# Weights and down pieces split in place in the ring, and the second norm's root inside tile 6's softplus

### What does this kernel compute?

```python
def layer1(x):                      # then layernorm(x + layer1(x))
    h = x + mamba2(rmsnorm(x, ln1_w), w_in, conv_w, conv_b, A_log, D, dt_bias, w_out)
    h2 = rmsnorm(h, ln2_w)
    return h + silu(h2 @ gate_w.T) * (h2 @ up_w.T) @ down_w.T      # inner size 1792

def layer2(x):                      # then layernorm(x + layer2(x))
    return silu(x @ W_gate.T) * (x @ W_up.T) @ W_down.T            # inner size 1376
```

### Which lines change?

Three of the four raw blocks of a unit's weights land in the half of a ring slot that later holds the low parts, and the fourth (`a21`) in a small buffer beside it. The sums are formed in that half, and the low parts overwrite their own source. Down pieces land in the same way at their own ring position, with eight semaphores instead of two buffers. A slot is loaded only once the matmuls on it are done, so units are loaded three ahead instead of five, and GpSimd takes the low parts of unit u + 2 and then the sums of u + 3, where it took the sums of u + 4 and then the low parts of u + 3. Four activation buffers replace three and are first loaded at the third unit from the end of a phase instead of the second. The last down pieces of a phase are split one by one during the first down steps. Buffers of at least 512 bytes start on multiples of 64 bytes. The Newton root of the second norm for the first half of the tokens runs between the steps of the softplus in tile 6, and the first two pairs are normalized earlier. Semaphore declarations and renamed buffers are cut from the diff.

```diff
+A_BUFS = 3
 STEP_BUFS = 3
+RAW_BUFS = 4
+DN_SEMS = 8
 PAIRS = CPF
...
     def sb(name, shape, dt=F32, at=None):
         if at is not None:
             return nc.alloc_sbuf_tensor_at(name, [P, *shape], dt, offset=at)
+        size = 4 * int(np.prod(shape))
+        if size >= 512:
+            place[0] = (place[0] + 63) // 64 * 64
         t = nc.alloc_sbuf_tensor_at(name, [P, *shape], dt, offset=place[0])
-        place[0] += (4 * int(np.prod(shape)) + 31) // 32 * 32
+        place[0] += (size + 31) // 32 * 32
         return t
...
-
-    place[0] = rest_at
-    w32 = [None] * W_BUFS
+    apart_at = place[0]
+    a21 = [sb(f"a21_{i}", [BW]) for i in range(A_BUFS)]
     xf = [sb(f"xf{i}", [DM]) for i in range(4)]
     x32 = sb("x32", [6, BW])
-    w32[2] = sb("w32_2", [8, BW])
+    assert place[0] <= nc.sbuf_usable_end, (place[0], nc.sbuf_usable_end)
+
+    place[0] = rest_at
+    res = [sb(f"res{i}", [DM]) for i in range(CPF)]
+    araw = [sb(f"araw{i}", [HALF]) for i in range(RAW_BUFS)]
...
-    w32[0] = sb("w32_0", [8, BW])
-    w32[1] = sb("w32_1", [8, BW])
-    d32 = [sb(f"d32_{i}", [DM]) for i in range(2)]
-    araw = [sb(f"araw{i}", [HALF]) for i in range(STEP_BUFS)]
     a_hi = [sb(f"a_hi{i}", [HALF], F32R) for i in range(STEP_BUFS)]
-    res = [sb(f"res{i}", [DM]) for i in range(CPF)]
-    assert place[0] <= nc.sbuf_usable_end, (place[0], nc.sbuf_usable_end)
+    assert place[0] <= apart_at, (place[0], apart_at)
...
-                if g < 2:
-                    sp.dma_start(early[g][:, 0:4, :], w_gu[weight_row(g)]).then_inc(early_in[g], 16)
-                elif g < UNITS:
-                    reached(sp, wt_lo, 4 * (g - W_BUFS + 1))
-                    sp.dma_start(w32[g % W_BUFS][:, 0:4, :], w_gu[weight_row(g)]).then_inc(w32_in[g % W_BUFS], 16)
-
-            def load_down(d):
-
-                reached(sp, down_lo, d - 1)
-                sp.dma_start(d32[d % 2][:], w_dn[weight_row(d)]).then_inc(d32_in[d % 2], 16)
+                ph = max(p for p in range(NPH) if U0[p] <= g)
+                s = slot_of(ph, g - U0[ph])
+                reached(sp, sums_ready, 4 * (g - A_BUFS + 1))
+                sp.dma_start(a21[g % A_BUFS][:], w_gu[weight_row(g)][:, 0, :]).then_inc(raw_w_in[g % SLOTS], 16)
+                sp.dma_start(slot_raw[s][:, 0:3, :], w_gu[weight_row(g)][:, 1:4, :]).then_inc(raw_w_in[g % SLOTS], 16)
+
+            def load_down(ph, f):
+
+                d = U0[ph] + f
+                reached(sp, down_hi, d - DN_SEMS + 1)
+                sp.dma_start(dn_raw[pos_of(ph, f)][:], w_dn[weight_row(d)]).then_inc(raw_dn_in[d % DN_SEMS], 16)
+
+            def load_downs(ph, freed):
+
+                for f in range(FS[ph]):
+                    if units_before(ph, f) == freed:
+                        load_down(ph, f)
             def load_pair(ph, j):
...
-            for g in range(2):
+            for g in range(3):
                 load_weights(g)
             for c in range(CPT):
...
                 mixer_slot(Tile(NT1 - 3), c)
-            for c in range(CPT):
-                mixer_slot(Tile(NT1 - 2), c, ahead=False)
-
-            sp.wait_ge(xbc_ready, CONV_G * NT1)
-            sp.wait_ge(halo_ready, NT1)
+            load_weights(3)
+            mixer_slot(Tile(NT1 - 2), 0, ahead=False)
             load_pair(0, 0)
             load_pair(0, 1)
+            mixer_slot(Tile(NT1 - 2), 1, ahead=False)
             mixer_slot(Tile(NT1 - 1), 0, ahead=False)
-            sp.wait_ge(yz_ready, NCH - CPT)
-            sp.wait_ge(cdec_ready, NCH - CPT)
-            sp.wait_ge(y_summed, NCH - CPT)
-            load_weights(2)
             load_pair(0, 2)
...
+                sp.wait_ge(xbc_ready, CONV_G * NT1)
+                sp.wait_ge(halo_ready, NT1)
                 sp.wait_ge(yz_ready, NCH)
                 sp.wait_ge(y_full, NCH)
                 sp.wait_ge(y_summed, NCH)
-                load_weights(3)
+                sp.wait_ge(cdec_ready, NCH)
                 sp.wait_ge(out_full, NCH)
-                load_weights(4)
...
+
+            def load_next(ph, v):
+
+                last = last_down(ph, v)
+                if last == FS[ph] - 1:
+                    sp.wait_ge(acc_full, CPF * (2 * ph + 2))
+                else:
+                    sp.wait_ge(step_done, step0(ph) + FS[ph] + last + 1 - (2 * ph + 1))
+                load_weights(U0[ph + 1] + v)
             for ph in range(NPH):
...
-                    if f < F - 3:
-                        if g + 5 < U0[ph] + F:
-                            load_weights(g + 5)
-                    if f == F - 4:
-                        load_down(g + 4 - F)
-                        load_down(g + 5 - F)
+                    if f == 0 and ph:
+                        for v in range(SLOTS):
+                            if last_down(ph - 1, v) + 2 >= FS[ph - 1]:
+                                load_next(ph - 1, v)
+                    if f and f + 3 < F:
+                        sp.wait_ge(gate1_full, g)
+                        load_weights(g + 3)
+                    if f >= F - 3:
+                        sp.wait_ge(gate1_full, g)
+                        load_downs(ph, f - (F - 4))
                     if ph and f == 4:
                         for c in range(CPF):
                             store_y(ph - 1, 1, c)
-                    if f >= F - 3:
-                        for d in range(F):
-                            if units_before(ph, d) == f - (F - 4) and d + 2 < F:
-                                load_down(U0[ph] + d + 2)
                     store_act(g)
...
-                    if f == F - 2:
-                        for n in range(STEP_BUFS):
+                    if f == F - 3:
+                        for n in range(RAW_BUFS):
                             load_act(ph, 0, n)
                 for s in range(2):
                     for f in range(F):
                         n = s * F + f
...
-                            if ph < NPH - 1:
-                                for v in range(3):
-                                    load_weights(U0[ph] + F + v)
-                        if n + STEP_BUFS < 2 * F:
-                            load_act(ph, (n + STEP_BUFS) // F, (n + STEP_BUFS) % F)
+                            sp.wait_ge(gate1_full, U0[ph] + F)
+                            load_downs(ph, 4)
+                        if n + RAW_BUFS < 2 * F:
+                            load_act(ph, (n + RAW_BUFS) // F, (n + RAW_BUFS) % F)
...
                         if s == 1 and ph < NPH - 1:
-                            for v in range(2):
+                            for v in range(SLOTS):
                                 if f == last_down(ph, v) + 2:
-                                    load_weights(U0[ph] + F + 3 + v)
+                                    load_next(ph, v)
             for c in range(CPF):
...
-                slot, src = slot_at(g), early[g] if g < 2 else w32[g % W_BUFS]
-                if g in (2, 3):
-                    act.wait_ge(wt_lo, 4 * (g - 1))
+                slot = slot_at(g)
                 act.wait_ge(sums_ready, 4 * (g + 1))
-                nc.scalar.activation(slot_hi[slot][:], src[:, 1:8, :].rearrange("p b (k m) -> p b k m", k=2),
+                nc.scalar.activation(slot_hi[slot][:], slot_raw[slot][:].rearrange("p b (k m) -> p b k m", k=2),
                                      ACT.Copy).then_inc(wt_hi, 1)
...
                 nc.scalar.activation(u2[g % 2][:], b1[:], ACT.Copy).then_inc(p1_copied, 1)
                 if ph == 0 and u < 2:
                     y_or_square(u)
-                if u + 3 < F:
-                    if u == 0 and ph:
-                        steps_before(act, step0(ph) - 1)
-                    if u >= 1:
-                        act.wait_ge(gate1_full, g)
-                    high_of_weights(g + 3)
-                else:
-                    act.wait_ge(gate1_full, g)
+                if u and u + 2 < F:
+                    high_of_weights(g + 2)
+                if u == 0 and ph:
+                    for v in range(2):
+                        if last_down(ph - 1, v) + 5 >= FS[ph - 1]:
+                            high_of_weights(g + v)
+                if u == F - 1:
+                    for n in range(2):
+                        high_of_act(ph, n)
+                act.wait_ge(gate0_full, g + 1)
+                reached(act, prod0_ready, g - 1)
+                nc.scalar.activation(sg[g % 2][:], b1[:], ACT.Silu).then_inc(silu0_done, 1)
+                act.wait_ge(gate1_ready, g + 1)
+                nc.scalar.activation(b4[:], b4[:], ACT.Silu).then_inc(silu1_done, 1)
+                if u == 0 and ph:
+                    high_of_weights(g + 2)
+                if u >= F - 3:
                     for f in range(F):
                         if units_before(ph, f) == u - (F - 4):
                             high_of_down(ph, f)
-                act.wait_ge(gate0_full, g + 1)
-                reached(act, prod0_ready, g - 1)
```

(140 more changed lines are left out.)

4 lines of the change are left out of this document (removed).

### Where does the old version spend its time?

The page is one execution under the profiler, slowest core; times in us unless marked ns, Lnnn a source line. Parts: engine busy times, 40 slices in busy tenths (PEclk is TensorE's granted clock), DMA queues, the critical chain, the costliest instruction groups (busy, mean ns, idle before and its releaser), DMA issues.

```text
span 1214.8 us, 15380 instructions
## 1 busy us (share of the span) xinstructions
PE 1069.2 (88%) x5074; PEld 871.0 (72%) x5074; DVE 772.4 (64%) x1401; ACT 468.2 (39%) x785; POOL 667.3 (55%) x633
## 2 busy tenths in 40 slices
PE   5898898879539999889999996999999798999896
PEld 4776776767328888667788885877888676888784
DVE  6888888799964654567376443654854383765454
ACT  4555565555333333333233333432333242333320
POOL 6453544557546884462678744527764534974200
PEclk9899999999869999889999998999999898999998
DMA  4201112110322433553325346351354523234523
GB/s 174 70 30 66 36 60 69 44 52 27 121 69 74 152 139 122 167 180 121 123 86 170 109 147 217 113 165 52 104 174 164 191 89 129 95 139 148 164 94 123
DMA packets 60837, 138.82 MB, mean 114 GB/s; under 512 B 6880, under 2 KB 6880, under 8 KB 60640
## 3 DMA queue, kind: packets, MB, share of 16 engines
q1 hardware_dynamic: 60768, 137.95, 33.4%
HBM read 94.93 MB, written 42.99 MB: 114 GB/s over the span
## 4 chain that ended last, share of the span: by engine, by line
PE 56%; DVE 18%; DMA 9%; issue 7%; POOL 4%; ACT 4%; SPq 1%; DVEq 0%; ACTq 0%
PE bank L731 31%; DVE acc L1241 5%; PE bank L789 5%; PE bank L790 5%; PE bank L791 5%; DMA d<-in_w_dn 4%; DMA araw<-act_scratch 3%; POOL dn_lo L1611 2%; PE bank L589 2%; PE bank L590 2%; PE bank L591 2%; DVE a_lo L1372 1%; POOL w L1589 1%; POOL slot_lo L1605 1%; PE bank L723 1%
## 5 line engine op out<-in xcount | busy, mean ns | idle before, releaser
L1605 POOL TENSOR_TENSOR slot_lo<-w,slot_hi 128x448 fp32r<-128x448 f32 x192 | 221.6, 1186 | 151.0 <-ACT slot_hi L958 151.0
L731 PE MATMUL bank<-hf_hi,slot_hi 128*128 128x512 f32 x700 | 273.3, 390 | 10.1 <-DVE hf_lo L1365 10.1
L731 PE MATMUL bank<-hf_lo,slot_hi 128*128 128x512 f32 x700 | 273.1, 390 | 0.0
L731 PE MATMUL bank<-hf_hi,slot_lo 128*128 128x512 f32 x700 | 272.8, 390 | 0.0
L789 PE MATMUL bank<-dn_hi,a_hi 128*128 128x512 f32 x400 | 168.1, 420 | 46.4 <-DVE a_lo L1372 43.6
L1372 DVE TENSOR_TENSOR a_lo<-araw,a_hi 128x512 fp32r<-128x512 f32 x100 | 98.9, 1001 | 136.5 <-ACT a_hi L1010 136.1
L790 PE MATMUL bank<-dn_lo,a_hi 128*128 128x512 f32 x400 | 164.8, 412 | 0.0
L791 PE MATMUL bank<-dn_hi,a_lo 128*128 128x512 f32 x400 | 163.9, 410 | 0.0
L731 PEld LDWEIGHTS bank<-hf_hi,slot_hi 128*128 128x128 f32 x700 | 131.8, 188 | 37.9 <-issue 10.4
L1589 POOL TENSOR_TENSOR w<-w 128x256 f32<-128x256 f32 x192 | 141.4, 759 | 21.4 <-DMA w<-in_w_gu 17.6
L731 PEld LDWEIGHTS bank<-hf_hi,slot_lo 128*128 128x128 f32 x700 | 131.8, 188 | 27.5
(11 more groups left out here) (160 smaller groups left out, 1792.8 us busy)
## 6 DMA issues: line engine op xcount, KB each, us to landing
act_scratch<-prod SPq DMA_DIRECT2D x50, 512.0 KB, 2.9
araw<-act_scratch SPq DMA_DIRECT2D x100, 256.0 KB, 2.9
w<-in_w_gu SPq DMA_DIRECT2D x48, 512.0 KB, 4.2
d<-in_w_dn SPq DMA_DIRECT2D x50, 256.0 KB, 2.9
xin<-in_x SPq DMA_DIRECT2D x16, 256.0 KB, 3.4
xres<-in_x SPq DMA_DIRECT2D x16, 256.0 KB, 2.6
h_scratch<-h1b SPq DMA_DIRECT2D x16, 256.0 KB, 2.4
xh_scratch<-xres SPq DMA_DIRECT2D x16, 256.0 KB, 2.0
```

The source lines that it names most:

```text
L731: mm = nc.tensor.matmul(psum[:], w[slot][:, wb, k, :], h[:, xb, k, :], start=start and k == 0 and i == 0, stop=k == 1 and i == 2, skip_gro ...
L1605: G.tensor_tensor(lo[:, part], w[:, part], hi[:, part].bitcast(F32), ALU.subtract).then_inc(wt_lo, 1)
```

### How long did it take before?

| | |
|---|---|
| median of 3 runs | 1217.29 us (1216.49 to 1217.94) |
| profiled execution, its own time | 1216.74 us |
| its span in the profile | 1214.8 us |
| mean granted TensorE clock | 0.955 |
| TensorE (PE) busy | 1069.2 us, 88% |
| VectorE (DVE) busy | 772.4 us, 64% |
| GpSimd (POOL) busy | 667.3 us, 55% |
| ScalarE (ACT) busy | 468.2 us, 39% |

### What was predicted before the run?

TensorE was taken to set the pace, with its idle time and the slow clock behind it to be won. 35 + 8 + 6 - 10 = 39 us saved gave 1178 us, range 1155 to 1206.

### What happened to the run time?

Run time went down by 3.4%.

The kernel takes 1176.93 us (median of 4 runs, 1170.55 to 1181.12) where it took 1217.34 us. The ratio is 0.966, with a 95% interval of 0.963 to 0.969. The profiled execution took 1181.12 us, and its span is 1179.4 us.

A forecast was written before the change was run, and what follows sets the result against it.

The forecast's parts named there:

- 35 us of waits: Down steps: of TensorE's 43.6 us of waits for a_lo, 35 us go as pieces land in the ring and activations load earlier.
- 8 us of slow clock: Down steps: by estimate 8 us of half-clocked matmuls behind the waits for a_lo go with them.
- 6 us at the end of the mixer: End of the mixer, where TensorE waits for xf: moving the root into the softplus is credited with 6 us.
- 10 us for weights prepared late: Units: 10 us charged for ScalarE waiting for sums and the last slots of a new phase loaded late.
- the transfer of 7.67 us: Down steps: one activation transfer holding the chain 7.67 us, cited with two staging buffers and activations asked for last.
- Four activation loads issued earlier: End of a phase: activation loads issued two units before the end, part of the 35 us of waits expected to go.
- The loop of sums, copy and low parts: Units: 9.5 us without slack; stretched to 10.8 us, 50 units lose 65 us, giving 1233 us; chance of slower 0.09.

### Why was the prediction right?

The forecast was 1178 us, faster, as a sum of 35 us of waits, 8 us of slow clock and 6 us at the end of the mixer, less 10 us for weights prepared late. The kernel takes 1176.93 us. The main cause of the gain: **TensorE no longer stands at the down steps. Its waits for a_lo (the low part of an activation piece, the last thing that a down step needs) fell from 43.6 to 4.5 us, because down pieces no longer come two at a time and weight loads no longer stand before the activations in SyncE's queue.** The first half of this the forecast named and a run isolated; the weight loads, and GpSimd's sums that moved with them, it did not name, and for their part the cause is argued from the traces and not shown by a run.

The direction and the total were right, the total in part by luck: two terms were too small, the clock's (13 us for 8) and the charge (16 us for 10), and they nearly cancel. The terms as measured, 39.1, 13, 5.5 and -16.3 us, make 41 us, while the span of the profiled execution fell by 35.4 us. Most of the rest is 4.0 us of waits for xf, which are new in the down steps of phase 0 and which the forecast did not have, and 2.6 us by which this execution was late in the mixer already.

**The waits at the down steps: right in size, 39.1 us for 35, and in part for another reason.** The forecast expected these waits to go because down pieces land in the ring and activations are asked for earlier. With eight staging buffers in place of two for down pieces in the kernel before, and nothing else, the waits before the first down step of each phase fell from 5.25, 5.17, 4.55 and 2.57 us to 0.81 us, and the kernel took 1199.29 us, some 18 us less than before. So where the pieces land is not what counts for that part; that up to eight are in flight is. The rest of the waits we read as a matter of weight loads and of the sums formed from them, and the transfer of 7.67 us that the forecast held up as a sign of the staging buffers is one of theirs: in the kernel before, three loads of 512 KB were issued at the first down step ahead of the fourth activation piece, and later ones held SyncE until a staging buffer was free (82.3 us in all). After the change SyncE asks for a slot's weights only once its down pieces are used. With the loads the sums moved too: in the kernel before, GpSimd forms twelve of them in a row at the first down step (9.8 us), and with the activation load put ahead of the weights ScalarE stood 7.06 us for what GpSimd does after them, and TensorE 3.5 us. After the change these sums come in the second sweep. No run moved the weight loads or these sums alone, so the way from the run with eight buffers to the change is read from the traces and not isolated: 17.1 us between the two spans (22.4 us between the medians), of which 29.4 us in the down steps and 5.2 us up to the first unit, less 17.7 us in the units. The eight buffers alone won 6.4 us in the down steps and the 14.3 us before them, so less than half of what the change won there (50.1 us) is isolated.

**Four activation loads issued earlier: credited, and worth little.** With three activation buffers and the later issue put back into the kernel after, it took 1181.08 us, 4.2 us more, and the waits for a_lo 9.3 us.

**That the new order of instructions would do it alone: refuted.** In the kernel before, the activation load put ahead of the last down pieces and the weights gave 1217.82 us, no gain; the change's later splits of down pieces, with two buffers, gave 1262.47 us. ScalarE works in order and met the late transfers elsewhere.

**Slow clock behind the waits: right in kind, too small, 13 us by estimate for 8.** Here is the down step after such a wait in phase 1, in the kernel before (TensorE's timeline).

```profile
742.27 0.80 PE L789 MATMUL bank<-dn_hi,a_hi 128*128 128x512 f32 x1 [5.17 <-DVE a_lo L1372]
742.86 0.63 PE L790 MATMUL bank<-dn_lo,a_hi 128*128 128x512 f32 x1
743.29 0.63 PE L791 MATMUL bank<-dn_hi,a_lo 128*128 128x512 f32 x1
...
747.13 0.44 PE L791 MATMUL bank<-dn_hi,a_lo 128*128 128x512 f32 x1
747.41 0.39 PE L789 MATMUL bank<-dn_hi,a_hi 128*128 128x512 f32 x1
747.64 0.40 PE L790 MATMUL bank<-dn_lo,a_hi 128*128 128x512 f32 x1
```

The first twelve matmuls start 0.43 us apart, at 1.2 GHz, and the next 0.23 us apart, at 2.4 GHz: 5.14 us where 2.8 would do, so a wait of 5.2 us costs 7.5. From the first unit to the last down matmul the kernel saved 32.4 us, of which 25.5 are TensorE's waits in sum (46.6 to 21.1 us), and 6.9 the clock and the rest. The units that became longer have some 6 us of slow clock of their own, so by estimate the gross gain of clock was about 13 us, against 8 forecast.

**The root in the softplus: right, 5.5 us for 6.** The forecast credited 6 us for moving the second norm's root, eleven small steps on VectorE, from the end of the mixer into the softplus of tile 6. From the same point of tile 6's end (the sum `h1b` before the softplus) to the first unit the stretch went from 75.1 to 69.5 us. That point itself was reached 2.6 us later in the profiled execution after, which is why the first unit starts only 2.9 us earlier; this is not the root's doing, as the eight kernels profiled here reach it at 288.6 to 291.7 us, those with the root moved and those without alike. The first unit starts at 359.4 to 362.0 us in the four with it moved and at 364.9 to 367.2 us in the other four. No run moved the root alone. The first two lines are from the kernel before, in the chain of waits; the next two from the timeline of VectorE after, in which the same operation stands between steps of the softplus.

```profile
314.22 1.20 DVE h_tmp L1153
315.44 0.98 DVE h_rstd L1155
```

```profile
297.20 0.98 DVE L1157 SCALAR_TENSOR_TENSOR h_rstd<-h_tmp,h_rstd 128x8 f32<-128x8 f32 x1
...
298.62 0.17 DVE L1157 SCALAR_TENSOR_TENSOR h_rstd<-h_tmp,h_rstd 128x8 f32<-128x8 f32 x1
```

Eight elements per partition take about 1 us while GpSimd works and 0.17 us from 298.2 to 300.7 us, when it is idle. So the ten steps of the root took 10.6 us where they stood and take 4.5 us where they are now. Even these cost nearly nothing: the softplus took 6.1 us alone (291.73 to 297.86 us, before) and takes 6.2 us with the root between its steps (294.44 to 300.68 us, after), where the forecast had VectorE losing something. The Trainium skill, "SBUF — State Buffer", section "SBUF: two separate sides", says that VectorE and GpSimd share a pair of ports as an exclusive lock, which a VectorE operation with two inputs in SBUF or a GpSimd operation holds for the whole instruction. The traces agree: in the kernel before, the long steps last about as long as one of GpSimd's operations beside them (steps of 1.05 us beside low parts of 1.10 us). VectorE then idles 5.53 us before `att`, and TensorE waits 6.9 us for y_lo_b, so the root's former place is not all won.

**The charge for weights: too small, 16.3 us for 10, and of its two reasons only the waiting for sums held in phases 1 to 3.** The forecast put it down to the last slots of a new phase, loaded late, and to ScalarE waiting for sums. The third unit of phases 1, 2 and 3 takes 13.8, 14.0 and 14.1 us and not 9.52, and the fourth and fifth of phase 0 11.0 us each. After the change, GpSimd in the first units of phase 1, then ScalarE in the second, then TensorE in the third (timelines):

```profile
606.43 4.50 POOL L1607 TENSOR_TENSOR slot_lo<-slot_raw,slot_hi 128x448 fp32r<-128x448 f32 x4 [7.30 <-ACT slot_hi L966]
```

```profile
606.25 0.59 ACT L1039 ACTIVATE u<-bank 128x512 f32<-128x512 f32 x1
613.85 1.70 ACT L966 ACTIVATE slot_hi<-slot_raw 128x1792 fp32r<-128x1792 f32 x1 [7.01 <-POOL slot_raw L1591]
615.46 0.58 ACT L1053 ACTIVATE sg<-bank 128x512 f32<-128x512 f32 x1
617.40 0.58 ACT L1055 ACTIVATE bank<-bank 128x512 f32<-128x512 f32 x1 [1.36 <-DVE bank L1465]
617.90 0.59 ACT L1039 ACTIVATE u<-bank 128x512 f32<-128x512 f32 x1
```

```profile
622.28 0.50 PE L741 MATMUL bank<-hf_hi,slot_hi 128*128 128x512 f32 x1 [2.08 <-DVE u L1450]
```

ScalarE waits 7.01 us for sums that GpSimd formed last, after 7.30 us of its own idle time; the next unit's `u` is late, and TensorE idles 2.08 us and runs slow behind it. With those sums formed in GpSimd's idle time, and nothing else changed, the kernel took 1165.72 us, and the three units took 9.5, 9.5 and 9.7 us. So in phases 1 to 3 the late loading cost nothing. In phase 0 a late load did cost: GpSimd waits 6.55 us for weights that SyncE asked for only at 390.17 us, 13 us after the first unit had ended, once a store of `xres`, which had waited for GpSimd, had landed:

```profile
394.51 0.74 POOL L1586 TENSOR_TENSOR slot_raw<-a,slot_raw 128x256 f32<-128x256 f32 x1 [6.55 <-DMA slot_raw<-in_w_gu]
```

**The loop of sums, copy and low parts, feared as the way to a slower kernel: it did not bind.** The forecast worked out 9.5 us for it and named its stretching to 10.8 us as the way to 1233 us. It takes 9.2 us (613.85 to 623.03, from one copy to the next), and TensorE's units later in the phase are 9.52 us, as before. Only behind a late start does it set the pace: in phase 0 the copies at 397.50, 406.68 and 415.86 us make up 0.3 us a unit, so two units were long. The durations from the whole span (0.76 and 1.19 us) include the waits of other stages; inside the units of phase 1 a low part takes 1.12 us, and the four sums 2.95 us together.

### What carries over to other kernels?

Where one engine in order both splits what is loaded and feeds the critical path, count the pieces in flight: with two, late transfers stood in front of a silu, and neither of the two orders tried here mended that, while eight buffers alone won 1.5%. A load that lands in its final place can't be asked for before the place is free. After a change that shortens a prefetch, look at the first units of every phase: there it took its price here, and the remedy was idle time on the engine beside it.

### What did the runs show of the hardware that was not expected?

In the kernel after, a wait of only 2.08 us inside the units was followed, 1.1 to 1.6 us after the restart, by some 3.4 us at 1.2 GHz, in all three phases, so that the unit lost 4.2 to 4.6 us. That does not always happen: with three activation buffers the same waits of 2.05 to 2.07 us cost 4.5 us in phase 1 and only 2.9 and 3.2 us in phases 2 and 3, where no such slow stretch followed, and with two down pieces in flight it was the same. The wait of 0.8 us before the down steps of phase 1 had no such sequel (clock 1.00 in that stretch). Most operations of eight elements per partition on VectorE took 0.17 us alone and 1.0 to 1.2 us beside GpSimd. And executions of the kernel after lie further apart (1170.6 to 1181.1 us) than the first ones of the kernel before (1216.5 to 1217.9 us), though later runs of that one spread from 1210.4 to 1223.1 us; differences under some 4 us are not read from single executions here.
